# Grouped size tests, direct jumps into bodies and branch hints on TensorE in an attention and expert kernel

### What is the reference?

```python
# attention on x mixed by a per-batch 64x64 matrix
h = einsum('bct,bcd->bdt', x, weights[itok_B_0_15])
q, k, v = rotary(h @ Wq), rotary(h @ Wk), h @ Wv      # 16 heads of 64
x = x + (softmax(causal(q @ k.T) / 8) @ v) @ Wo
# per-batch adapter, then a mixture of three experts
y = einsum('bij,bkj->bik', x, adapter_weight[itok_B_1_14])   # 1024x1024 each
scores = softmax(concat([y, modality_ratio(y)]) @ gate_w + gate_b)
top_val, top_idx = top_k(scores, 2)      # renormalized; top_idx of token 0 of the batch
for i in range(2):                       # experts: tanh, gelu, silu
    j = top_idx[:, 0, i]
    moe += top_val[..., i:i+1] * (act_j(y @ w1[j] + b1[j]) @ w2[j] + b2[j])
x = x + moe
```

### Which lines change?

On TensorE the spans of both sized experts are loaded into registers ahead of the first expert's second half, and a tree of tests there (`hint_span`) places one hint for the body of the first sized expert that will be taken. `near_span` replaces `for_span` on TensorE: all tests come first, each path ends in one jump to its body, the bodies follow, and each body ends in a jump to a common end, with a hint placed inside the body at its second half (not for size 4, whose body is the last). The jump into the second sized expert's body has no hint. The outer loops of all five engines get a hint for their back edge; on the four others it stands at the head of each turn, on TensorE behind the experts. `for_span` is still what VectorE and ScalarE use.

```diff
+        def hint_span(eng, size, low=SPAN0, high=BB):
+
+            if low == high:
+                return {low: eng.mark_branch_hint_location()}
+            middle = (low + high + 1) // 2
+            with eng.If(size >= middle):
+                marks = hint_span(eng, size, middle, high)
+            with eng.Else():
+                marks.update(hint_span(eng, size, low, middle - 1))
+            return marks
+
+        def near_span(eng, first, size, name, marks, body):
+
+            only = [eng.engine]
+
+            def choose(low, high):
+
+                if low == high:
+                    ins = eng.br(f"{name}_body{low}")
+                    if marks:
+                        ins.branch_hint(marks[low])
+                    return
+                middle = (low + high + 1) // 2
+                eng.br_lt(size, middle, on_true=f"{name}_under{middle}", on_false=f"{name}_from{middle}")
+                with nc.body(f"{name}_from{middle}", valid_engines=only):
+                    choose(middle, high)
+                with nc.body(f"{name}_under{middle}", valid_engines=only):
+                    choose(low, middle - 1)
+
+            choose(SPAN0, BB)
+            for n in range(BB, SPAN0 - 1, -1):
+                with nc.body(f"{name}_body{n}", valid_engines=only):
+                    out_mark = body(nc.s_assert_within(first, 0, BB - n, skip_runtime_bounds_check_because=
+                                                       "the router keeps first + size within the block"), n)
+                    leave = eng.br(f"{name}_end")
+                    if n > SPAN0:
+                        leave.branch_hint(out_mark)
+            nc.switch_bb(f"{name}_end")
...
-            with sp.Fori(0, NBLK - 1) as i:
+            with nc.Fori(0, NBLK - 1, engines=[sp.engine], hint_back_edge=True) as i:
                 iteration(i, False)
             iteration(NBLK - 1, True)
...
+                found = [(pe.value_load(spans[0:1, 0, e:e + 1], min_val=0, max_val=BB - SPAN0),
+                          pe.value_load(spans[0:1, 1, e:e + 1], min_val=SPAN0, max_val=BB)) for e in FFN_ORDER[1:]]
+                marks = hint_span(pe, found[0][1])
                 for x in range(NE):
                     def pieces(first, n):
                         for j in range(int(x == 0), 2):
+                            if j == 1 and SPAN0 < n and x > 0:
+                                out_mark = pe.mark_branch_hint_location()
                             with pe.Fori(0, NC // RING) as g:
...
-                    for_span(pe, k, FFN_ORDER[x], pieces)
+                    near_span(pe, *found[x - 1], f"expert{x}_{'last' if k.last else 'loop'}",
+                              marks if x == 1 else None, pieces)
...
                 experts(k)
+                again = pe.mark_branch_hint_location()
                 use = [k.use[j] + (USE_SLABS[j] + NF // 2) for j in range(2)]
                 project(k.pos + POS_O, use, k.slab, range(NWO - FIRST))
...
-            with pe.Fori(0, NBLK - 1) as i:
-                iteration(i, False)
+            only = [pe.engine]
+            turn = nc.alloc_registers("turn", engines=only)
+            nc.regs_mov(turn, 0)
+            nc.br("turn_loop", engines=only)
+            with nc.body("turn_loop", valid_engines=only):
+                again = iteration(nc.snap(turn, min_val=0, max_val=NBLK - 2), False)
+                nc.regs_alu(turn, turn, 1, op=ALU.add)
+                pe.br_lt(turn, NBLK - 1, on_true="turn_loop", on_false="turn_end").branch_hint(again)
+            nc.switch_bb("turn_end")
             iteration(NBLK - 1, True)
```

More of the change, by code:

```diff
@@ L610, in iteration @@
                         pool.dma_start(xT[:, c, :], x_cols[i + 1, :, c, :]).then_inc(xT_landed[h], 16)
-            with pool.Fori(0, NBLK - 1) as i:
+            with nc.Fori(0, NBLK - 1, engines=[pool.engine], hint_back_edge=True) as i:
                 iteration(i, False)
@@ L931, in pieces @@
                                                  (first, n))
+                        return out_mark if SPAN0 < n and x > 0 else None
                     if x == 0:
@@ L965, in iteration @@
                 project(k.pos + POS_O, use, k.slab, range(NWO - FIRST, NWO))
-            with pe.Fori(0, NBLK - 1) as i:
-                iteration(i, False)
+                return again
+            only = [pe.engine]
[7 more added lines that the diff above has]
+            nc.switch_bb("turn_end")
             iteration(NBLK - 1, True)
@@ L1227, in iteration @@
                 project(k, POS_O, k.slab, [k.use[j] + (USE_SLABS[j] + NF // 2) for j in range(2)], split_next)
-            with act.Fori(0, NBLK - 1) as i:
+            with nc.Fori(0, NBLK - 1, engines=[act.engine], hint_back_edge=True) as i:
                 iteration(i, False)
@@ L1632, in iteration @@
                         split_next)
-            with dve.Fori(0, NBLK - 1) as i:
+            with nc.Fori(0, NBLK - 1, engines=[dve.engine], hint_back_edge=True) as i:
                 iteration(i, False)
```

### What did one profiled run look like?

How to read it: one execution, slowest core, us unless ns; L and a number is a source line. 1 busy time by engine, 2 the same in 40 slices (tenths; PEclk the granted TensorE clock), 3 DMA queues, 4 the chain that set the end, 5 groups by cost and what they waited for, 6 DMA issues and landing times.

```text
span 2324.7 us, 36100 instructions
## 1 busy us (share of the span) xinstructions
PE 2125.5 (91%) x11458; PEld 1820.6 (78%) x11458; DVE 1440.3 (62%) x1738; ACT 1040.3 (45%) x1373; POOL 385.4 (17%) x211
## 2 busy tenths in 40 slices
PE   9998999999897899999988999999998899679976
PEld 7776887787797788777878988778788787458876
DVE  4665778865454557886546664888654466655445
ACT  3433655544244345554414444555433245653333
POOL 3552123430000003333000001344200000000000
PEclk9998999999998979999998997999999899989988
DMA  4212655532653745653266574555246367864633
GB/s 162 73 63 105 214 190 196 192 120 83 195 166 106 250 140 193 214 198 104 82 187 187 173 240 152 191 193 188 87 125 182 108 205 242 293 210 137 199 102 109
DMA packets 227883, 380.93 MB, mean 164 GB/s; under 512 B 82149, under 2 KB 147685, under 8 KB 225637
## 3 DMA queue, kind: packets, MB, share of 16 engines
q1 hardware_dynamic: 226532, 369.99, 49.0%
q0 software_dynamic: 1152, 8.39, 1.0%
HBM read 344.77 MB, written 33.55 MB: 163 GB/s over the span
## 4 chain that ended last, share of the span: by engine, by line
PE 55%; DVE 13%; issue 11%; ACT 8%; POOL 5%; DMA 4%; SPq 2%; ACTq 0%; DVEq 0%; POOLq 0%
PE banks L622 16%; PE banks L624 16%; PE banks L623 16%; DVE w_lo_t L1238 5%; ACT w_hi_t L975 3%; POOL scratch L574 3%; DMA raw<-in_adapter_w 3%; PE banks L730 2%; PE banks L731 2%; DVE row_max L1290 1%; DVE scratch L1286 1%; PE banks L748 1%; POOL scratch L576 1%; ACT scratch L1043 1%; DVE row_sum L1294 1%
## 5 line engine op out<-in xcount | busy, mean ns | idle before, releaser
L1238 DVE TENSOR_TENSOR w_lo_t<-raw,w_hi_t 128x1024 fp32r<-128x1024 f32 x576 | 743.8, 1312 | 109.5 <-ACT w_hi_t L975 93.6
L975 ACT ACTIVATE w_hi_t<-raw 128x1024 fp32r<-128x1024 f32 x576 | 593.7, 1054 | 338.9 <-PE banks L624 238.8
L622 PE MATMUL banks<-ha_hi,w_hi_t 128*128 128x512 f32 (+1 forms) x1536 | 569.4, 371 | 21.5 <-DVE ha_lo L1238 12.2
L624 PE MATMUL banks<-ha_hi,w_lo_t 128*128 128x512 f32 (+1 forms) x1536 | 560.5, 365 | 0.0
L623 PE MATMUL banks<-ha_lo,w_hi_t 128*128 128x512 f32 (+1 forms) x1536 | 560.4, 365 | 0.0
L622 PEld LDWEIGHTS banks<-ha_hi,w_hi_t 128*128 128x128 f32 x1536 | 294.5, 192 | 72.4 <-issue 23.0
L622 PE MATMUL banks<-yy,w_hi_t 128*128 (+1 forms) x768 | 268.9, 350 | 72.8 <-issue 63.4
L624 PEld LDWEIGHTS banks<-ha_hi,w_lo_t 128*128 128x128 f32 x1536 | 294.3, 192 | 40.9
L623 PEld LDWEIGHTS banks<-ha_lo,w_hi_t 128*128 128x128 f32 x1536 | 294.5, 192 | 38.4
L623 PE MATMUL banks<-yy,w_hi_t 128*128 (+1 forms) x768 | 264.5, 344 | 0.0
L624 PE MATMUL banks<-yy,w_lo_t 128*128 (+1 forms) x768 | 263.9, 344 | 0.0
(11 more groups left out here) (140 smaller groups left out, 2729.0 us busy)
## 6 DMA issues: line engine op xcount, KB each, us to landing
raw<-in_adapter_w SPq DMA_DIRECT2D x256, 512.0 KB, 4.4
raw<-in_w SPq DMA_DIRECT2D x192, 512.0 KB, 3.3
qk_land<-in_wq SPq DMA_DIRECT2D x32, 512.0 KB, 4.9
qk_land<-in_wk SPq DMA_DIRECT2D x32, 512.0 KB, 5.7
raw<-in_wv SPq DMA_DIRECT2D x32, 512.0 KB, 4.1
raw<-in_wo SPq DMA_DIRECT2D x32, 512.0 KB, 4.7
y_dram<-yy SPq DMA_DIRECT2D x32, 512.0 KB, 6.1
yy<-y_dram SPq DMA_DIRECT2D x32, 512.0 KB, 7.1
```

The costliest lines, as they stand in the source:

```text
L622: pe.matmul(dst, l_hi, r_hi, start=start, stop=False)
L624: return pe.matmul(dst, l_lo, r_hi, start=False, stop=stop)
L975: return act.activation(dst, src, ACT.Copy)
L1238: return dve.tensor_tensor(dst, src, hi.bitcast(F32), ALU.subtract)
```

### How fast was the old version?

| what | value |
|---|---|
| median of the timed runs | 2326.43 us |
| the profiled execution: its time | 2326.45 us |
| its span | 2324.7 us |
| TensorE matmuls, busy | 2125.5 us (91%) |
| VectorE, ScalarE, busy | 1440.3 us (62%), 1040.3 us (45%) |
| mean granted TensorE clock | 0.955 |
| share of the chain that ended last | TensorE 55%, VectorE 13%, "issue" 11% |
| TensorE idle ahead of the first sized expert, blocks 1 to 4 | 6.36, 8.29, 7.13, 3.57 us |
| TensorE idle ahead of the second sized expert | 10.99, 4.11, 11.26, 11.72 us |
| TensorE idle at the outer loop's two back edges | 4.68, 3.07 us |

### What did the forecast say?

The prediction took TensorE, interrupted mostly by its own instruction stream, to bound the expert stretch. It summed 18 + 20 + 5 + 2 - 2 - 5 = 38 us less, giving 2288 us, between 2268 and 2316.

### Did it help?

Faster: a run takes 3.8% less time than it did.

The changed kernel takes 2237.64 us (median of four runs, 2233.98 to 2240.12), the kernel before 2326.39 us beside it. The ratio is 0.962, with a 95% interval of 0.9601 to 0.9639: 88.8 us faster.

The account below looks back on a forecast made before the run.

Parts of the forecast that it names:

- 5 had been forecast: Expert stretch: about 5 us of the gain returned as waits for the weight splits and drains.
- two or three missed jumps in a row: TensorE's waits of 11 us between the two sized experts: a single missed jump seems to cost 3 to 5 us.
- one miss of about 4: Unhinted jump into the second sized expert's body: about 4 us left at each, so 38 us becomes about 18.
- 20 us were forecast for the second entries: Between the two sized experts: hinted exit and tests standing together take 20 us off the waits of 38.
- the clock was priced at 2 us: After body entries, TensorE runs a while at the lower clock; shorter waits give back some 2 us.
- The two back edges were forecast at 5 us: Back edge of TensorE's outer loop: the hint saves 5 of the 7.8 us waited there.
- the four early register loads were counted as a cost: Ahead of the sized experts: four early loads and a second tree of tests cost 2 us.
- the hint for the first sized expert's body was given 18 us: First sized expert's four entries: a hint a whole expert's matmuls ahead hides about 18 of 26 us.
- The strongest way to the other side: Hints evict code small loops need or add jumps: some ten places cost 1 us more, 2336 us; slower, chance 0.06.

### Why was the prediction right in its direction and wrong in its size?

**What happened.** The change took 88.8 us off a TensorE-bound kernel by removing pauses in which TensorE had no instruction to run, and with them most of the low clock that had followed. By the trace, TensorE's pauses at its jumps fell by 25.4 us at the entries of the first sized expert, 26.4 at those of the second and 7.7 at the outer loop's back edges, while small ones elsewhere grew by 2.8, net: 56.7 less in all; and the same matmuls took 33.5 us less, as fewer of them ran at half clock. The experiments cut the same gain another way. By what each part brought when it was put in or taken out, three causes of nearly equal size made it: the first sizes and positions loaded early, instead of just ahead of the tests (27.5 and 30.8 us, measured with nested and with grouped tests); grouped tests with one direct jump and a hinted exit (28.4 and 31.7 us, of which the exit hints, taken away alone, are 9.0); and the hinted back edge of TensorE's outer loop (24.8 us when its hint alone was taken away). The forecast was 2288 us, within 2268 to 2316; the kernel took 2237.64.

**Right: TensorE's own instruction stream was the bound at these places, and waiting less there shows in the end time.** The "issue" waits fell from 74.8 to 18.1 us, and only 4.7 us, net, came back in the stretches between the places that the change acts on; 5 had been forecast. The Trainium skill, "Runtime: NRT & Kernel Launch", section "Instruction fetch mechanics", says that a taken branch to a page that is not held forces a fetch before execution goes on. The traces agree as far as they can: a jump over other bodies costs 3.3 to 3.6 us more idle time without a hint than with one (the exits from the first sized expert's body), and the queue that fetches instructions moved 113 packets before and 96 after.

**Right in the mechanism, too small in size: 11 us is a chain of three jumps.** The forecast took a wait of 11 us for two or three missed jumps in a row. Counted from the router's choices in the reference, the first sized expert has size 6 and the second size 4 in blocks 1, 3 and 4, and 4 and 5 in block 2; the trace has matmuls of three lengths to match, which start 173 ns apart for size 6, 147 for 5 and 120 for 4. In the nested layout, going from size 6 to 4 takes three far jumps, that is jumps over the code of whole bodies: out over the bodies of 5 and 4, on to the tests for small sizes, on to the body of 4. In block 2 one far jump is left, and the wait was 4.11 us. The count is read from the order of the code; the waits fit it, also at the first sized expert, where with nested tests and early loads two far jumps left 5.70 us and one left 0.6 to 0.9. The change left 3 us, where one miss of about 4 had been forecast: 20 us were forecast for the second entries, and the trace has 38.1 - 11.7 = 26.4 us of idle time saved there (11.7 is the sum of the four waits after).

**Wrong: the clock was priced at 2 us, and it was 33.5.** By the trace this is the largest mis-sized term; what the loads and the hint below were given wrongly shares the same microseconds, cut another way. The forecast looked at the 5 us of half clock behind one expert entry, which by themselves are some 2.5 us lost at one of eight entries, and never at the stretch behind a back edge. There a pause of 4.7 us was followed by 28 us at 0.50, through all the short matmuls of the mixing. The two back edges were forecast at 5 us and saved 34.0 in the trace, 26.3 of them beyond the pauses themselves. With only that hint taken away, pauses of 2.77 and 3.21 us came back and the kernel took 2262.42 us, 24.8 more. The Trainium skill, "TensorE: Matmul & The Clock Gate", Part 1, section "What's actually happening", states that the idle state is 1.2 GHz and the busy one 2.4; the granted clock here shows those two levels, 0.50 and 1.00.

**Wrong: the four early register loads were counted as a cost, and they were a gain of about 28 to 31 us.** The forecast put them, with the second tree of tests, at 2 us against the change. Moving them alone, with nested tests kept, took the kernel from 2294.0 to 2266.5 us, and the wait ahead of the first sized expert, in block 1, from 6.94 to 0.85 us. With grouped tests, moving them back cost 30.8 us, and each first entry became 2.6 to 3.7 us longer. Of the two differences 18.7 and 21.5 us are waits at the eight entries, and the rest is what follows them: the same matmuls took 11.3 and 8.4 us less, as fewer of them ran at the low clock.

**Wrong: the hint for the first sized expert's body was given 18 us, and it brings none.** Without it the kernel takes 2234.77 us, against 2237.64 with it, and the first sized expert is entered after 0.2 to 0.9 us. Of the 25.4 us of waits that stood there before, 23 are gone without the hint, by the early loads and the grouped tests. In the sum this error partly hid the one on the loads: that the forecast had most of what the first entries saved is luck, as it gave it to the wrong part of the change.

**The strongest way to the other side did not come.** The forecast feared that hints fetch code in the place of code still needed, 1 us at each of some ten places. This would have shown as new waits. The largest new one is 2.29 us, at the start of the last block, which the loop is left for, and together the small waits elsewhere grew by 2.8 us, net, against a gain of 88.8.

**Open.** Why a load just ahead of the tests costs 3 us or more, while the trace shows no busy engine there, is not settled. That an early load lets the tests and the fetch run under the matmuls still queued is an inference. That each load waits until the queued matmuls are through does not fit the trace: eight other register loads of a block stand among short matmuls and leave one wait of 0.25 us in block 1, and 0.1 us or less in the other blocks. An explanation would also have to say why an unhinted jump costs under 1 us at the first sized expert and 3 us at the second. The hints of the other four engines were not tried alone; the back edges with them are worth 30.3 us, TensorE's hint alone 24.8; the four runs without that hint lie between 2255.92 and 2268.57 us, which covers the difference. That what an unhinted jump waits for is the fetch of its code is the reading that fits all of this; no trace shows a fetch itself.

### What carries over to other kernels?

Price a pause of TensorE by what runs behind it: read the granted clock from the pause to the place where it is 1.00 again, as here a pause of 3 us ahead of short matmuls cost 12 us, and one ahead of long ones an estimated 1.5 to 3 on top of itself (half of the 3 to 6 us at 0.50 behind it). Load the registers that a branch depends on well ahead of it, and put all tests before all bodies so that one far jump remains; in this kernel each of the two, the second with hinted exits, was worth some 28 to 32 us without any hint at the entry. Hint the jumps that remain long ahead, first the outer back edge (24.8 us here) and the exits over other bodies (9.0 us), and try each hint by itself: the one for the first entry brought nothing.

### What was unexpected in the hardware?

- The low clock behind a pause lasted about 28 us where TensorE went on in matmuls of 128 columns (busy for 27.07 of 28 us), and it held at 1.00 through the same matmuls where no pause came ahead of them. It rose after TensorE had gone on to 512 columns.
- Moving four small register loads of each block, with no other change, was worth 27.5 us, though they are in no row of the busy engines, and eight other loads of each block leave hardly any idle time.
- An unhinted jump over bodies cost 0.2 to 0.9 us behind the first expert's 512-column matmuls and 2.9 to 3.1 us behind a sized body's, with the same early loads.
